# Where VectorE's masking and row maximum stand in each step of a two-layer graph attention kernel

## The chip, the core and the metric

The kernel runs on one core of one Trainium2 chip. The metric is the device time of one execution in microseconds (us), as the median of several runs. The engines are named as the profile names them: PE is TensorE (PEld its weight loads), DVE is VectorE, ACT is ScalarE, POOL is GpSimd, SP is SyncE, which here only issues DMAs.

## What is computed

There are 16 graphs of 512 nodes with 384 features, and two layers. Each layer is a norm with a ReLU, then attention with 12 heads of width 32 under a bias from the adjacency, and a residual. Cut to what matters:

```python
h = maximum(layernorm(x), 0)                       # 512 x 384 for each graph
# layer 0
s = (q @ k.T) / sqrt(32) + beta * adj;  s = where(adj > 0, s, -9e15)
x = x + softmax(s) @ v
# layer 1, on a fresh h of the new x
s = (q @ k.T) / sqrt(384) + 2 * adj                # rows that are all zero give probability 0
x = x + (softmax(s) @ v) @ Wo.T + bo
```

## The kernel before

The work goes layer by layer, and within a layer graph by graph. A graph is 48 **steps**: step n is head u = n // 4 and row tile t = n % 4, that is 128 query rows by 512 keys. Every engine has its own program, a walk over graphs and steps (`walk`, `job`), and the programs meet only at semaphores. Each engine does its own instructions strictly in the order written, so the order is written out by hand, as lags in steps behind the scores (lines 51 to 64).

What happens to tile n, with the names that the rows use:

- **Scores.** At the head of step n PE multiplies q and k of the head into one of two PSUM banks (`s_ps`, L908). It first waits until the masking of tile n-2 is done, which frees the bank.
- **Masking and row maximum.** DVE reads `s_ps` and the bias and writes the negated masked scores (`masked`, four slots) and the row's negated maximum (`neg_max`) in one custom instruction and a short readout (both L806). It waits for the scores of step n, and for the softmax of tile n-4.
- **Softmax.** ACT does the exponential with the row sum (`probs`, L618) as soon as the row maximum is there.
- **Transpose.** In step n+2 PE turns `probs` into one of two PSUM banks (`t_ps`, four matmuls of 128 columns, L925). So in step n+1 it turns tile n-1, into the bank that tile n-3 had. For this it waits until tile n-3 has been copied out, by whichever engine copies that tile:

```python
before = n - T_BANKS
if by_act(before % STEPS):
    wait(pe, act_copied, of.count(len(tiles_of[True]), copies(True, before + 1)))
else:
    wait(pe, dve_copied, of.count(len(tiles_of[False]), copies(False, before + 1)))
```

- **Copy.** The turned tile goes to SBUF (`pt`). ACT copies (L606) the even tiles of layer 0 and two of three in layer 1; DVE copies (L788) the odd tiles of layer 0 and those with n % 3 == 2 in layer 1. DVE's copy of tile n-3 stands in DVE's step n (`LAG_DVE_COPY = 3`). So DVE copies at the even steps of layer 0 and at the steps with n % 3 == 2 of layer 1.
- **Weighing.** At the lags of `LAG_WEIGH` PE multiplies the copied tiles of four heads with v (`o_ps`, L877). These fall in steps 3, 5, 7, 9, then 19 to 25 and 35 to 41, the odd ones; the first of each four waits for all 16 copies of its group.

Around this PE does **side tasks** behind the transpose of a step: q, k and v of later heads and of the next graph, turned rows of h and of the output, the projection of layer 1 (`m_ps`, three banks, planned by `side_tasks`). Of most of them ACT takes the upper half in the next step, and DVE takes the **lower half** (`lower_part`) two steps after the task's last step: L657 or L662 for q and k, L649 for h, L652 for the attention rows, L642 for v and L634 for the projection of layer 1. The lower half frees the task's bank for PE.

A step of DVE's `job` before the change is, in this order: lower halves, statistics of the next graph's rows (L669, steps 4 to 7), output factors (`out_rows`: L722, L728, L737, L757, at steps 10, 13, 15 and 16 and 32 steps later each), in layer 1 the row totals (L779, every fourth step), the copy of tile n-3, and then the masking of tile n.

Of the kernel before, what the change touches and what calls it, by code (L numbers as in the profile page):

```python
# [28 lines left out]
ALU = mybir.AluOpType  # L29
# [6 lines left out]
T = N // P  # L36
# [3 lines left out]
STEPS = H * T  # L40
# [3 lines left out]
BIG = 3.0e38  # L44
# [53 lines left out]
def wait(eng, sem, value):  # L98

    if value > 0:  # L100
        eng.wait_ge(sem, value)
# [69 lines left out]
def layer_pass(nc, layer, x_in, adj, w_in, b_in, beta, x_out):  # L171

    first = layer == 0
# [6 lines left out]
    moments_step = stats_steps[-1] + 1  # L180
# [4 lines left out]
    scale = {n: 1.0 for n in names}  # L185
    scale["q"] = float(np.float32(HD ** -0.5)) if first else float(np.float32(D ** -0.5)) / 2
    negate = -1.0 if first else -2.0
# [11 lines left out]
    with ctx:  # L199
        def sb(name, shape, dt=F32):  # L200
            return ctx.enter_context(nc.sbuf_tensor(f"{name}_{layer}", shape, dt))

        def psum(name, shape):
            return ctx.enter_context(nc.psum_tensor(f"{name}_{layer}", shape, F32))

        def sem(name):
            return ctx.enter_context(nc.semaphore(f"{name}_{layer}"))
# [3 lines left out]
        bias = sb("bias", [P, 2, T, N])  # L211
# [8 lines left out]
        masked = sb("masked", [P, 4, N])  # L220
# [3 lines left out]
        neg_max = sb("neg_max", [P, 2, H, T])  # L224
# [14 lines left out]
        else:  # L239
# [12 lines left out]
        s_ps, t_ps, m_ps = (psum(n, [P, b, N]) for n, b in (("s_ps", 2), ("t_ps", T_BANKS), ("m_ps", M_BANKS)))  # L252
# [7 lines left out]
        adj_loaded = [sem(f"adj_loaded{s}") for s in range(2)]  # L260
        stacked = [[sem(f"stacked{s}{j}") for j in range(GH)] for s in range(2)]
        scores_done, masked_done, probs_done, turned = (
            sem(n) for n in ("scores_done", "masked_done", "probs_done", "turned"))
# [7 lines left out]
        if first:  # L271
            bias_steps, bias_done, updated = sem("bias_steps"), sem("bias_done"), sem("updated")
        else:
            halved, folded, total_done, size_done, kept_done = (
                sem(n) for n in ("halved", "folded", "total_done", "size_done", "kept_done"))
# [4 lines left out]
        def bank_of(kind, k):  # L280
            return side[place[kind, k]][4]
# [13 lines left out]
        def tasks_at(step, graph, which):  # L295

            if step < 0:
                step, graph = step + STEPS, graph.prev()
                if not graph.exists():

                    return
            for steps, kind, k, off, _ in side:
                of = Graph(graph.c + off)
                if of.exists() and (step in steps if which is None else step == steps[which]):
                    yield kind, k, of, steps

        def tile_of(step, graph, lag):

            n, g = step - lag, graph
            while n < 0:  # L310
                n, g = n + STEPS, g.prev()
            return (g, n) if n < STEPS and g.exists() else None

        def group_of(step, graph, lag):

            at = tile_of(step, graph, lag)
            if at and at[1] % GT == 0:
                return at[0], at[1] // GT
            return None

        def free_slot(eng, graph, u):

            wait(eng, weighed, graph.count(G * T, T * ((u - PT_SLOTS) // GH + 1)))
# [302 lines left out]
        def _(dve):  # L626
# [39 lines left out]
            def statistics(g, t):  # L666

                dve.wait_ge(next_loaded[t], g.count(16, 16))
                nc.vector.bn_stats(stat[:, t, :], x_next[:, t, :]).then_inc(stat_done, 1)  # L669

            def moments_wait(g):

                dve.wait_ge(stat_done, g.count(T, T))
                wait(dve, ln_steps, g.count(LN_STEPS, 0))

            def moments():
                for t in range(T):
                    last = nc.vector.bn_aggr(mean_var[:, t, :], stat[:, t, :])
                last.then_inc(mv_done, 1)
# [78 lines left out]

            def job(g, steps):
                for step in steps:  # L760
                    for kind, k, of, _ in tasks_at(step - 2, g, -1):
                        if kind != "turn_out" and not (first and kind == "value"):
                            lower_part(kind, k, of, bank_of(kind, k))
                    if g.exists() and g.next().exists():
                        if step in stats_steps:
                            statistics(g.next(), stats_steps.index(step))
                        if step == moments_step:
                            moments_wait(g.next())
                    for stage, lag in enumerate((LAG_COPY, LAG_OUT, LAG_NORM)):
                        at = group_of(step, g, lag)  # L770
                        if at:
                            out_rows(*at, stage)
                    if not first:
                        at = tile_of(step, g, LAG_TOTAL)
                        if at and at[1] % T == 0:
                            of, u = at[0], at[1] // T

                            dve.wait_ge(folded, of.count(3 * H, 3 * u + 3))
                            nc.vector.tensor_reduce(total[:, of.slot(), u, :], halves[:, u % 2, :, 0:N // 16], AX.X,  # L779
                                                    ALU.add).then_inc(total_done, 1)  # L780
                    at = tile_of(step, g, LAG_DVE_COPY)
                    if at and not by_act(at[1]):
                        of, n = at
                        u, t = n // T, n % T

                        dve.wait_ge(turned, of.count(STEPS, n + 1))
                        free_slot(dve, of, u)
                        nc.vector.tensor_copy(pt[:, u % PT_SLOTS, :, t * P:(t + 1) * P],  # L788
                                              t_ps[:, n % T_BANKS, :].rearrange("p (c q) -> p c q", c=T)
                                              ).then_inc(dve_copied, 1)  # L790
                    if g.exists():
                        n = step
                        u, t = n // T, n % T

                        dve.wait_ge(scores_done, g.count(STEPS, n + 1))
                        if n == 0 and not (g.c == 0):
                            if first:
                                dve.wait_ge(bias_done, g.count(T, T))
                            else:
                                dve.wait_ge(adj_loaded[g.slot()], g.slot_count(16))  # L800
                        wait(dve, probs_done, g.count(STEPS, n - 3))
                        if not first:
                            wait(dve, halved, g.count(STEPS, n - 3))

                        dve.nop(nofuse=True)
                        nc.vector.tensor_tensor_reduce(  # L806
                            out=masked[:, n % 4, :], in0=s_ps[:, n % 2, :], in1=bias[:, g.slot(), t, :], scale=negate,
                            scalar=BIG, op0=ALU.add, op1=ALU.min, accum_out=neg_max[:, g.slot(), u, t:t + 1]
                        ).then_inc(masked_done, 1)
                        if step == moments_step and g.next().exists():  # L810
                            moments()

            walk(dve, head, job)


# [148 lines left out]
```

## Time and profile before

| what | value |
|---|---|
| median of 3 runs | 2441.2 us (2439.71 to 2441.24) |
| the profiled execution | 2440.71 us, its span 2438.9 us |
| busy share PE, DVE, ACT, POOL | 96%, 79%, 81%, 64% |
| one graph of layer 0, of layer 1 | 68.9 us, 77.6 us |

The profile shows one execution. Its own time is 1.8 us above its span, and 0.5 us below the median of the runs. The graphs repeat: of 15 graphs in a row of a layer each takes the same time to within 0.15 us, so one graph of each layer stands for all. A matmul's record ends at a modelled time, and records of neighbouring matmuls overlap, so PE's busy share hides short waits; the starts of PE's instructions tell more. An instruction of DVE or ACT starts about 0.08 us before the record of the one ahead of it ends, when nothing is waited for.

### The profile page before, as it was taken

How to read it: one execution, taken by the hardware profiler on the slowest of the kernel's cores; microseconds unless marked ns; L12 is line 12 of the kernel's file. 1: busy time of each engine (PE TensorE's matmuls, PEld its weight loads, DVE VectorE, ACT ScalarE, POOL GpSimd, SP SyncE). 2: the span in 40 equal slices, each digit the busy share in tenths (PEclk: the TensorE clock that was granted, in tenths of full speed). 3: DMA queues.
4: the chain of work that ended last, by engine and by line, in shares of the span. 5: the costliest groups of instructions: out<-in, count | busy, mean ns of one | idle time of the engine just before them, and what ended most of it. 6: DMA issues, size and time to landing. Idle time of an engine off the chain costs nothing.

```text
span 2438.9 us, 52577 instructions
## 1 busy us (share of the span) xinstructions
PE 2336.6 (96%) x15168; PEld 1681.8 (69%) x15168; DVE 1923.3 (79%) x4968; ACT 1978.6 (81%) x4648; POOL 1564.8 (64%) x2014
## 2 busy tenths in 40 slices
PE   6999999999999999996799999999999999999997
PEld 4677677676677676773567777776776777767775
DVE  4888888888888888876578787877888787887876
ACT  4888888888888888885588887888878888788875
POOL 6333443433434443412599998899988999899986
PEclk9999999999999999998899999999999999999999
DMA  5444444544544445433344244533544244433432
GB/s 158 109 115 112 126 111 129 132 111 109 132 112 117 120 111 135 125 83 108 95 122 110 63 123 109 135 78 83 135 109 130 59 108 119 125 104 69 124 79 66
DMA packets 168810, 268.24 MB, mean 110 GB/s; under 512 B 26192, under 2 KB 78416, under 8 KB 168528
## 3 DMA queue, kind: packets, MB, share of 16 engines
q1 hardware_dynamic: 168528, 264.87, 41.7%
q8 instruction: 129, 2.11, 0.4%
q14 instruction: 153, 1.25, 0.2%
HBM read 88.61 MB, written 25.17 MB: 47 GB/s over the span
## 4 chain that ended last, share of the span: by engine, by line
PE 45%; ACT 3%; issue 2%; POOL 2%; DVE 1%; SPq 0%; DMA 0%; DVEq 0%; ACTq 0%; POOLq 0%
PE m_ps L822 16%; PE t_ps L925 14%; PE o_ps L877 7%; PE s_ps L908 6%; ACT probs L618 1%; PE m_ps L860 1%; PE m_ps L838 1%; POOL halves L495 1%; POOL halves L500 1%; PE m_ps L833 1%; ACT h L537 0%; DVE pt L788 0%; ACT pt L606 0%; ACT at_hi L549 0%; SPq L372 0%
## 5 line engine op out<-in xcount | busy, mean ns | idle before, releaser
L806 DVE CUSTOM_DVE_ANT_0 masked<-s_ps,bias 128x512 f32<-128x512 f32 x1536 | 1050.2, 686 | 281.9 <-PE s_ps L908 241.1
L618 ACT ACTIVATE probs<-masked,neg_max 128x512 f32<-128x512 f32 x1536 | 1105.4, 720 | 180.4 <-DVE neg_max L806 167.3
L925 PEld LDWEIGHTS t_ps<-ident,probs 128*128 128x128 f32 x6144 | 723.7, 141 | 506.6 <-ACT probs L618 309.1
L925 PE MATMUL t_ps<-ident,probs 128*128 128x128 f32 x6144 | 953.7, 277 | 40.1 <-ACT probs L618 24.9
L606 ACT ACTIVATE pt<-t_ps 128x512 f32<-128x512 f32 x896 | 531.8, 594 | 194.7 <-PE t_ps L925 184.1
L908 PE MATMUL s_ps<-qk_stack 96*128 96x512 f32 x1536 | 666.3, 434 | 8.0 <-DVE neg_max L806 8.0
L495 POOL TENSOR_TENSOR halves<-masked 128x256 f32<-128x256 f32 x768 | 547.1, 733 | 93.0 <-DVE neg_max L806 75.5
L788 DVE COPY pt<-t_ps 128x512 f32<-128x512 f32 x640 | 438.3, 685 | 89.0 <-PE t_ps L925 87.8
L500 POOL TENSOR_TENSOR halves<-halves 128x512 f32<-128x512 f32 (+2 forms) x576 | 475.7, 826 | 45.2
L877 PE MATMUL o_ps<-pt,v_sb 128*32 128x512 f32 x3072 | 407.9, 604 | 1.7 <-issue 1.7
L486 POOL TENSOR_TENSOR x<-x,update 128x512 f32<-128x512 f32 x48 | 61.7, 1286 | 526.6 <-DVE update L757 526.6
L908 PEld LDWEIGHTS s_ps<-qk_stack 96*128 96x128 f32 x1536 | 290.5, 189 | 35.1 <-DVE neg_max L806 8.2
L618 ACT ACTIVATION_READ_ACCUMULATOR probs<-masked,neg_max 128x1 f32 x1536 | 293.4, 191 | 0.0
L822 PE MATMUL m_ps<-wv_hi,ht_hi 128*128 128x384 f32 x384 | 148.2, 386 | 3.2 <-DVE wv_lo L684 3.2
L877 PEld LDWEIGHTS o_ps<-pt,v_sb 128*32 128x32 f32 x3072 | 61.4, 108 | 118.0 <-issue 101.4
L822 PE MATMUL m_ps<-ht_hi,wq_hi 128*128 128x512 f32 x288 | 129.1, 448 | 6.9 <-DVE wo_lo L684 4.4
L822 PE MATMUL m_ps<-ht_hi,wk_hi 128*128 128x512 f32 x288 | 135.2, 469 | 0.0
L477 POOL TENSOR_TENSOR x<-x,row_bias 128x384 f32<-128x384 f32 x128 | 127.5, 1011 | 11.8 <-DMA x<-in_x_dram 10.9
L822 PE MATMUL m_ps<-wv_hi,ht_lo 128*128 128x384 f32 x384 | 133.5, 348 | 0.0
L822 PE MATMUL m_ps<-wv_lo,ht_hi 128*128 128x384 f32 x384 | 129.4, 337 | 0.0
L806 DVE DVE_READ_ACCUMULATOR2_ANT neg_max<- 128x1 f32 x1536 | 126.8, 83 | 0.0
L468 POOL TENSOR_SCALAR hole<-bias 128x512 f32<-128x512 f32 x64 | 123.2, 1924 | 5.4
(76 smaller groups left out, 2845.0 us busy)
## 6 DMA issues: line engine op xcount, KB each, us to landing
qk_stack<-qk_parts SPq DMA_DIRECT2D x1152, 128.0 KB, 2.4
bias<-in_adj_dram SPq DMA_DIRECT2D x32, 1024.0 KB, 8.2
x_next<-in_x_dram SPq DMA_DIRECT2D x64, 192.0 KB, 3.1
x<-in_x_dram SPq DMA_DIRECT2D x64, 192.0 KB, 3.0
between_dram<-x SPq DMA_DIRECT2D x64, 192.0 KB, 2.1
x_next<-between_dram SPq DMA_DIRECT2D x64, 192.0 KB, 3.3
x<-between_dram SPq DMA_DIRECT2D x64, 192.0 KB, 3.1
out_dram<-x SPq DMA_DIRECT2D x64, 192.0 KB, 4.0
```

Of the source, the lines that this page charges most:

```text
L468: nc.gpsimd.tensor_scalar(hole[:], tile, 0.0, MASKED, ALU.is_le, ALU.mult).then_inc(bias_steps, 1)
L477: nc.gpsimd.tensor_tensor(x_sb[:, t], x_sb[:, t], row_bias[:], ALU.add).then_inc(biased, 1)
L495: nc.gpsimd.tensor_tensor(halves[:, u % 2, t, :], masked[:, n % 4, 0:N // 2], masked[:, n % 4, N // 2:N], ALU.add).then_inc(halved, 1)
L500: nc.gpsimd.tensor_tensor(halves[:, u % 2, :, 0:w], halves[:, u % 2, :, 0:w], halves[:, u % 2, :, w:2 * w], ALU.add).then_inc(folded, 1)
L606: nc.scalar.activation(pt[:, u % PT_SLOTS, :, t * P:(t + 1) * P], t_ps[:, n % T_BANKS, :].rearrange("p (c q) -> p c q", c=T), ACT.Copy).th ...
L618: nc.scalar.activation(probs[:, n % 4, :], masked[:, n % 4, :], ACT.Exp, bias=neg_max[:, g.slot(), u, t:t + 1], scale=-1.0, accum_out=sums ...
L788: nc.vector.tensor_copy(pt[:, u % PT_SLOTS, :, t * P:(t + 1) * P], t_ps[:, n % T_BANKS, :].rearrange("p (c q) -> p c q", c=T)).then_inc(dv ...
L806: nc.vector.tensor_tensor_reduce(out=masked[:, n % 4, :], in0=s_ps[:, n % 2, :], in1=bias[:, g.slot(), t, :], scale=negate, scalar=BIG, op ...
L822: last = nc.tensor.matmul(out, *terms[n], start=n == 0, stop=n == len(terms) - 1)
L877: last = nc.tensor.matmul(o_ps[j * HD:(j + 1) * HD, :], v_sb[:, g.c % V_SLOTS, c, u * HD:(u + 1) * HD], pt[:, u % PT_SLOTS, c, :], start=c ...
L908: nc.tensor.matmul(s_ps[:, n % 2, :], qk_stack[:, slot, 0, j, t * P:(t + 1) * P], qk_stack[:, slot, 1, j, :], start=True, stop=True).then_ ...
L925: last = nc.tensor.transpose(t_ps[:, n % T_BANKS, c * P:(c + 1) * P], probs[:, n % 4, c * P:(c + 1) * P], ident[:])
```

## The change

In DVE's `job` the block that masks tile n and takes its row maximum moves from the end of the step to its head. The lower halves, the statistics, the output factors, the row totals and the copy of tile n-3 follow behind it. `moments()`, which stood behind the masking at step 8, now stands behind the copy of that step. No other engine's program is touched.

```diff
             def job(g, steps):
                 for step in steps:
+                    if g.exists():
+                        n = step
+                        u, t = n // T, n % T
+
+                        dve.wait_ge(scores_done, g.count(STEPS, n + 1))
...
+                        wait(dve, probs_done, g.count(STEPS, n - 3))
...
+                        nc.vector.tensor_tensor_reduce(
+                            out=masked[:, n % 4, :], in0=s_ps[:, n % 2, :], in1=bias[:, g.slot(), t, :], scale=negate,
+                            scalar=BIG, op0=ALU.add, op1=ALU.min, accum_out=neg_max[:, g.slot(), u, t:t + 1]
+                        ).then_inc(masked_done, 1)
                     for kind, k, of, _ in tasks_at(step - 2, g, -1):
                         if kind != "turn_out" and not (first and kind == "value"):
                             lower_part(kind, k, of, bank_of(kind, k))
...
                                               ).then_inc(dve_copied, 1)
-                    if g.exists():
-                        n = step
-                        u, t = n // T, n % T
-
-                        dve.wait_ge(scores_done, g.count(STEPS, n + 1))
...
-                        if step == moments_step and g.next().exists():
-                            moments()
+
+                    if g.exists() and step == moments_step and g.next().exists():
+                        moments()
```

Two places on DVE show it. The first is steps 32 to 34 of a graph of layer 0. L657 is the lower half due at step 32, the two copies are those of tiles 29 and 31, due at steps 32 and 34. In the kernel before they stand so:

```order
L657 SCALAR_TENSOR_TENSOR qk_parts<-m_ps,qk_bias,qk_parts 128x512
L788 COPY pt<-t_ps 128x4x128
L806 ISA masked,neg_max<-s_ps,bias 128x512
L806 ISA neg_max 128x1
L806 ISA masked,neg_max<-s_ps,bias 128x512
L806 ISA neg_max 128x1
L788 COPY pt<-t_ps 128x4x128
L806 ISA masked,neg_max<-s_ps,bias 128x512
```

The masks here are of tiles 32, 33 and 34. In the changed kernel the same place, which begins with the mask of tile 32, reads:

```order
L776 ISA masked,neg_max<-s_ps,bias 128x512
L776 ISA neg_max 128x1
L657 SCALAR_TENSOR_TENSOR qk_parts<-m_ps,qk_bias,qk_parts 128x512
L807 COPY pt<-t_ps 128x4x128
L776 ISA masked,neg_max<-s_ps,bias 128x512
L776 ISA neg_max 128x1
L776 ISA masked,neg_max<-s_ps,bias 128x512
L776 ISA neg_max 128x1
L807 COPY pt<-t_ps 128x4x128
```

The lower half and the copy of tile 29 now stand behind the mask of tile 32, and the copy of tile 31 behind that of tile 34.

The second place is step 29 of a graph of layer 1, with the output factor `kept` (L737) and the copy of tile 26. The kernel before, from the mask of tile 28 to that of tile 29:

```order
L806 ISA masked,neg_max<-s_ps,bias 128x512
L806 ISA neg_max 128x1
L737 SCALAR_TENSOR_TENSOR kept<-size,rsum 128x16
L788 COPY pt<-t_ps 128x4x128
L806 ISA masked,neg_max<-s_ps,bias 128x512
L806 ISA neg_max 128x1
```

The changed kernel, from the mask of tile 29 to that of tile 30:

```order
L776 ISA masked,neg_max<-s_ps,bias 128x512
L776 ISA neg_max 128x1
L737 SCALAR_TENSOR_TENSOR kept<-size,rsum 128x16
L807 COPY pt<-t_ps 128x4x128
L776 ISA masked,neg_max<-s_ps,bias 128x512
L776 ISA neg_max 128x1
```

The rows read alike, but the mask ahead of the factor and the copy is now that of the same step, 29, and no longer that of step 28.

## Rows read from the trace of the kernel before

**Rows 1.** The page: span, and busy time, share, instructions of engines.

```profile
span 2438.9 us, 52577 instructions
...
PE 2336.6 (96%) x15168; PEld 1681.8 (69%) x15168; DVE 1923.3 (79%) x4968; ACT 1978.6 (81%) x4648; POOL 1564.8 (64%) x2014
```

**Rows 2.** Busy by stretch: graph of layer 0, layer boundary, graph of layer 1.

```profile
core 0: us, PE busy (x) PEld busy (x) DVE busy (x) ACT busy (x) POOL busy (x), PEclk, DMA share, GB/s
242.40:311.30 68.90, 68.28 (x451) 48.48 (x451) 57.24 (x145) 59.77 (x142) 27.21 (x29) 1.00 0.45 120
1070.00:1177.00 107.00, 78.11 (x476) 51.03 (x475) 64.53 (x152) 65.92 (x147) 14.93 (x23) 0.87 0.37 105
1487.20:1564.80 77.60, 76.31 (x499) 55.81 (x498) 62.34 (x166) 63.20 (x150) 70.19 (x98) 1.00 0.41 104
```

**Rows 3.** Waits, whole span: engine, line <- releaser: us total, times, longest us.

```profile
DVE masked L806 <- PE s_ps L908: 241.1, 439, 2.2
...
PE t_ps L925 <- DVE pt L788: 14.6, 20, 1.5
```

**Rows 4.** Timeline of DVE, layer 0, steps 12 to 14: start us, us, instruction.

```profile
604.38 0.69 DVE L788 COPY pt<-t_ps 128x512 f32<-128x512 f32 x1
605.13 0.69 DVE L806 CUSTOM_DVE_ANT_0 masked<-s_ps,bias 128x512 f32<-128x512 f32 x1
...
606.27 0.69 DVE L806 CUSTOM_DVE_ANT_0 masked<-s_ps,bias 128x512 f32<-128x512 f32 x1 [0.44 <-PE s_ps L908]
...
606.89 0.69 DVE L788 COPY pt<-t_ps 128x512 f32<-128x512 f32 x1
607.85 0.69 DVE L806 CUSTOM_DVE_ANT_0 masked<-s_ps,bias 128x512 f32<-128x512 f32 x1 [0.28 <-ACT probs L618]
```

**Rows 5.** Timeline of PE, the same steps 12 to 14 of layer 0.

```profile
604.57 0.39 PE L908 MATMUL s_ps<-qk_stack 96*128 96x512 f32 x1
...
605.70 0.40 PE L908 MATMUL s_ps<-qk_stack 96*128 96x512 f32 x1
605.93 0.60 PE L925 MATMUL t_ps<-ident,probs 128*128 128x128 f32 x4
...
607.19 0.49 PE L908 MATMUL s_ps<-qk_stack 96*128 96x512 f32 x1
```

**Rows 6.** DVE's groups by line: busy us, mean ns | idle before, releasers.

```profile
L657 DVE SCALAR_TENSOR_TENSOR qk_parts<-m_ps,qk_bias,qk_parts 128x512 fp32r<-128x512 f32 x96 | 72.1, 751 | 25.7 <-ACT qk_parts L560 20.2
...
L669 DVE BATCH_NORM_STATS2 stat<-x_next 128x6 f32<-128x384 f32 x128 | 70.7, 554 | 14.1 <-DMA x_next<-between_dram 8.8 <-DMA x_next<-in_x_dram 5.3
L662 DVE TENSOR_TENSOR qk_parts<-m_ps,qk_parts 128x512 fp32r<-128x512 f32 x96 | 66.2, 690 | 23.6 <-ACT qk_parts L563 23.1
L779 DVE TENSOR_REDUCE total<-halves 128x4 f32<-128x128 f32 x192 | 53.3, 278 | 23.7 <-POOL halves L500 23.6
...
L642 DVE TENSOR_TENSOR v_sb<-m_ps,v_bias 128x384 f32<-128x384 f32 x64 | 35.4, 553 | 0.0
...
L737 DVE SCALAR_TENSOR_TENSOR kept<-size,rsum 128x16 f32<-128x16 f32 x48 | 33.4, 696 | 0.0
...
L722 DVE RECIPROCAL rsum<-sums 128x16 f32<-128x16 f32 x96 | 23.7, 247 | 0.0
```

**Rows 7.** Timeline of PE, layer 0, steps 32 to 35.

```profile
633.62 0.40 PE L908 MATMUL s_ps<-qk_stack 96*128 96x512 f32 x1
...
635.23 0.60 PE L925 MATMUL t_ps<-ident,probs 128*128 128x128 f32 x4
...
636.37 0.39 PE L908 MATMUL s_ps<-qk_stack 96*128 96x512 f32 x1
...
637.89 1.07 PE L877 MATMUL o_ps<-pt,v_sb 128*32 128x512 f32 x8
```

**Rows 8.** Timeline of DVE, layer 1, step 26: the copy of tile 23.

```profile
1840.72 0.68 DVE L788 COPY pt<-t_ps 128x512 f32<-128x512 f32 x1
```

**Rows 9.** Timeline of PE, layer 1, step 27: the transpose that waits for it.

```profile
1841.55 0.63 PE L925 MATMUL t_ps<-ident,probs 128*128 128x128 f32 x4 [0.76 <-DVE pt L788]
```

More of the change, by code:

```diff
@@ L760, in job @@
                 for step in steps:
+                    if g.exists():
+                        n = step
+                        u, t = n // T, n % T
+                        dve.wait_ge(scores_done, g.count(STEPS, n + 1))
+                        if n == 0 and not (g.c == 0):
+                            if first:
+                                dve.wait_ge(bias_done, g.count(T, T))
+                            else:
+                                dve.wait_ge(adj_loaded[g.slot()], g.slot_count(16))
+                        wait(dve, probs_done, g.count(STEPS, n - 3))
+                        if not first:
+                            wait(dve, halved, g.count(STEPS, n - 3))
+                        dve.nop(nofuse=True)
+                        nc.vector.tensor_tensor_reduce(
+                            out=masked[:, n % 4, :], in0=s_ps[:, n % 2, :], in1=bias[:, g.slot(), t, :], scale=negate,
+                            scalar=BIG, op0=ALU.add, op1=ALU.min, accum_out=neg_max[:, g.slot(), u, t:t + 1]
+                        ).then_inc(masked_done, 1)
                     for kind, k, of, _ in tasks_at(step - 2, g, -1):
@@ L790, in job @@
                                               ).then_inc(dve_copied, 1)
-                    if g.exists():
-                        n = step
-                        u, t = n // T, n % T
-                        dve.wait_ge(scores_done, g.count(STEPS, n + 1))
[L796 to L809, printed above, removed]
-                        if step == moments_step and g.next().exists():
-                            moments()
+                    if g.exists() and step == moments_step and g.next().exists():
+                        moments()
             walk(dve, head, job)
```

## The prediction

> **What bounds the kernel now.** I read the page first, then the busy time of single graphs, the waits, and last the starts on PE and DVE step by step. The page shows PE at 96% and DVE at 79% [rows 1]. One graph in the middle of each layer shows the same without start and end: PE is busy 68.28 of 68.90 us in layer 0 and 76.31 of 77.60 us in layer 1, at the full granted clock, while DVE has 57.24 and 62.34 us of work [rows 2]. So PE sets the pace. It lacks 0.62 and 1.29 us per graph; by the starts of its instructions against the same pair elsewhere it waits somewhat longer, some 1.1 and 2.1 us, since modelled record ends hide a part. If all waits vanished, the 31 steady graphs would give back about 50 us, and no order on DVE can give more.
>
> The waits show the other side. DVE's masking waits 241.1 us in all for scores of PE [rows 3], that is, DVE arrives early and PE late. PE waits for DVE's copies only 20 times, 14.6 us in all [rows 3]: today the copy is done well before PE wants its bank. What matters is how well. In step 12 of layer 0 the copy of tile 9 starts at 604.38 and the mask of tile 12 follows at 605.13 [rows 4]; the scores of step 12 started at 604.57, and the transpose of tile 11, which needs the bank that this copy frees, at 605.93 [rows 5]. The copy lies beside the scores, ahead of the mask, and is done 0.86 us before it is needed.
>
> **The change, part by part.** It adds and removes no work. It moves every lower half, factor, statistic, total and copy of a step behind that step's mask, and the mask waits for that step's scores. So the copy of tile n-3 can no longer run before the scores of step n. It has to fit between the scores of step n and the transpose of step n+1.
>
> The chain has four links, each read from rows.
> (a) Scores to mask: 604.57 to 605.13 is 0.56 us; where the scores follow a transpose they start earlier beside it, and the link is 0.66 us (607.19 to 607.85) [rows 4, 5].
> (b) Mask to the next instruction on DVE: 606.27 to 606.89, 0.62 us [rows 4].
> (c) What stands between mask and copy. A duration less the overlap of 0.07 to 0.08 us that (b) shows against the record of 0.69 us [rows 4]: L657 0.67, L662 and the factors of its width 0.61, L669, L642 and other halves of 384 columns 0.47, L737 0.62, L722 0.16, L779 0.20 us [rows 6].
> (d) Copy to transpose when PE waits for it: 1840.72 to 1841.55, 0.83 us [rows 8, 9].
> Without (c) the transpose of step n+1 can start no earlier than 2.01 us after the scores of step n (0.56 + 0.62 + 0.83), or 2.11 us with the longer link. Today it starts 1.36 us after them at step 12 [rows 5] and 1.61 us at step 32 [rows 7]. The difference is a new wait on PE, the engine that sets the pace, and nothing hides it: the rest of step n+1 and all later steps stand behind the transpose on PE.
>
> I laid this chain against PE's starts for all 24 copies of a graph of layer 0 and all 16 of layer 1; the pairs of steps 12 and 32 stand in the rows, the others are read likewise. Where step n+1 holds a weighing, its 1 us of matmuls stands ahead of the transpose and mostly covers the chain (2.6 us or more until the transpose for most).
>
> Layer 0, per graph (2.01 or 2.11, plus what stands between, less today's distance): step 0, 0.98 (L657, today 1.70); step 4, 1.17 (L657 and L669, today 2.08); step 10, 0.75 (L722, today 1.52); step 12, 0.65; step 14, 0.65 (today 1.46); step 16, 0.61 (L657, today 2.07); step 20, 0.70 (L657, today 2.08); step 26, 1.28 (L722, today 0.99); step 30, 0.19; step 32, 1.07 (L657, today 1.61); steps 42, 44 and 46, 0.58, 0.40 and 0.42; steps 22, 24 and 40 together 0.09. Two more waits come in front of the weighing that needs all 16 copies of its group: at step 35 the weighing starts 1.52 us after the scores of step 34 (636.37 to 637.89 [rows 7]) and would have to wait until 2.01, 0.49 us; at step 3 the same gives 0.30 us. Sum 10.3 us. Of PE's old waits 1.1 us (steps 6, 27 and 28, softmax late) fall away, since PE now arrives later. Net 9.2 us per graph.
>
> Layer 1, per graph: step 5, 0.43; 11, 0.43 (L779); 14, 0.88 (L642, today 1.60); 17, 1.20 (L662, today 1.52); 23, 0.46; 26, 0.45 on top of today's wait of [rows 9]; 29, 1.30 (L737, today 1.43); 32, 0.40; 35, 0.76; 44, 0.57; 47, 0.99 (factor and L779); weighing of step 3, 0.31; and 0.39 at step 31, where the projection wants a bank that a lower half, now behind the mask of step 30, frees later. Sum 8.6 us, less 1.2 us of old waits (steps 26, 28, 30 and 31). Net 7.4 us.
>
> Other edges of the move I cost at nothing. The lower halves of q and k come one mask (0.62 us) later, but the stacking by DMA that waits for them on SP's queue is due 12 steps later; the banks they free are wanted one step later at the closest, and only the place at step 31 comes out short. The row totals wait for POOL, and standing later they wait less. ACT gets its masks no later than today relative to PE, so its softmax stays ahead. `moments()` moves behind one copy, 0.6 us in a chain whose result is due nine steps later. If that cover were gone, each would cost at most one mask a graph, 0.6 us times 31, 19 us.
>
> Start and end of each layer have fewer of these steps, so I count 15.5 graphs of each: 15.5 x (9.2 + 7.4) = 257 us. The profiled execution took 2440.7 us, half a microsecond under the median of 2441.2 us; the sum is 2698 us.
>
> **The rivals.** First, what stands between mask and copy (c) is hidden, and only the bare chain is paid. Without (c) the sums are about 6.0 and 3.3 us, net 4.9 and 2.1, in all 109 us: 2550 us. For it speaks that a step which waits gives DVE time in the next one; against it, that DVE runs strictly in the order written, and in that order (c) lies between the same scores and the same transpose.
>
> Second, the opposite side: not slower. The masks come earlier, at steps where a lower half or a copy stood ahead of them, so the softmax is earlier and PE's 50 us of old waits go, with no new ones. It gives 2391 to 2441 us. It decides at one point: the distance from scores to the next transpose would have to be 2.0 us or more at nearly all copies. It is 1.36 and 1.61 us in the rows [rows 5, 7], and only the steps ahead of a weighing reach it. The Trainium skill (Perfetto Trace Analysis, Optimization Strategy) says to find what the most contended engine waits for and to let those dependencies start sooner; by that rule the earlier mask is a gain of up to those 50 us. The trace bears out that the mask would start sooner, and shows that the copy, which PE waits for as well, would start later by more.
>
> Third, worse: the many short waits cost PE its clock. The granted clock is 1.00 in both steady graphs with waits of 0.76 us in them, and 0.87 only at the layer boundary, where PE was busy 78 of 107 us [rows 2, 9]. If a tenth of PE's 2336.6 us of busy time [rows 1] fell to the lower of the two levels, 1.2 instead of 2.4 GHz, it would take twice as long there, some 234 us more: 2930 us. The Trainium skill (TensorE: Matmul & The Clock Gate, A second HAM failure mode: psum-queue depth-cycling) tells of a kernel in which frequent short idle times between groups of matmuls let the clock swing between its levels. With PE busy for nearly nine tenths of the time I give it little.
>
> **How the numbers follow.** The forecast, each term about as sized, has 0.82. The first rival has 0.10, the clock or another chain on top 0.05, not slower 0.03. The range is that of the forecast: at the lower end a quarter of the sum is covered (257 less 65, 2633 us), at the upper end none of the old waits falls away and every small edge is paid (15.5 x 2.3 = 36 and 19 us, 2753 us). The range leaves out 0.18. A measurement of this kernel can tell about 0.2% from no change; faster by more than that has 0.02, within it 0.01, slower 0.97.
>
> **What would show it.** In the profile after, PE's waits for DVE's copies grow from 14.6 us to some 200 us or more, spread over every graph, and the ones for the softmax shrink. A graph takes some 78 us in layer 0 and 85 us in layer 1. In step 12 of layer 0 the transpose starts 2.0 us after the scores instead of 1.4, in step 32 2.7 instead of 1.6. The masking follows the scores by 0.56 to 0.66 us nearly everywhere, and DVE's wait for scores grows. Wrong it would be if a graph kept its length, or grew by less than 5 us: then the copy is not what PE waits for. If the clock fell below 0.95 in a steady graph, the third rival is at work.

## The result, and the profile after

The changed kernel takes 2706.71 us (median of 5 runs, 2705.46 to 2710.75), the kernel before 2441.2 us. The ratio is 1.1092, with a 95% interval of 1.1077 to 1.1107. The forecast was 2698 us.

The page of the changed kernel, its span and its engines, beside [rows 1]:

```profile
span 2703.6 us, 52577 instructions
...
PE 2381.9 (88%) x15168; PEld 1667.3 (62%) x15168; DVE 1902.0 (70%) x4968; ACT 1980.7 (73%) x4648; POOL 1567.1 (58%) x2014
```

The work is the same: as many instructions on every engine. DVE is busy for 1902.0 us against 1923.3, in a longer span, and PE's share falls from 96 to 88%. PE's busy time is 45 us higher for the same instructions, so PE's rows show less idle time than the loss in the span; the starts of its instructions tell more. One graph of each layer, by the busy time in a stretch, beside [rows 2]:

```profile
273.00:351.20 78.20, 70.22 (x454) 48.05 (x458) 56.80 (x145) 60.41 (x144) 27.75 (x30) 1.00 0.40 105
1497.10:1582.60 85.50, 77.53 (x502) 55.42 (x498) 61.57 (x167) 63.07 (x149) 70.30 (x97) 1.00 0.37 97
```

A graph of layer 0 now takes about 78 us instead of 68.9, and one of layer 1 about 85.4 instead of 77.6, and PE stands idle for 8 us in each, where it lacked 0.6 and 1.3 us. The granted clock stays at 1.00. The waits of the changed kernel name what PE waits for, beside [rows 3]:

```profile
DVE masked L776 <- PE s_ps L909: 670.5, 789, 2.1
...
PE t_ps L926 <- DVE pt L807: 245.0, 369, 2.1
...
PE t_ps L926 <- ACT probs L618: 3.5, 7, 1.0
```

The wait for the softmax in the kernel before:

```profile
PE t_ps L925 <- ACT probs L618: 24.9, 64, 1.5
```

PE's waits for DVE's copies go from 20 with 14.6 us to 369 with 245.0 us, 230 us more, while the span grew by 264.7 us. Those for the softmax shrink from 24.9 to 3.5 us. DVE's masking waits for PE's scores for 670.5 us, where it waited 241.1 us: PE and DVE now wait for each other in turn, and both stand idle more. The chain of the forecast can be followed in one pair of steps: steps 12 and 13 of layer 0, DVE and then PE, beside [rows 4, 5]:

```profile
677.99 0.69 DVE L776 CUSTOM_DVE_ANT_0 masked<-s_ps,bias 128x512 f32<-128x512 f32 x1 [1.28 <-PE s_ps L909]
...
678.60 0.68 DVE L807 COPY pt<-t_ps 128x512 f32<-128x512 f32 x1
679.21 0.68 DVE L776 CUSTOM_DVE_ANT_0 masked<-s_ps,bias 128x512 f32<-128x512 f32 x1
```

```profile
677.41 0.40 PE L909 MATMUL s_ps<-qk_stack 96*128 96x512 f32 x1
...
678.56 0.39 PE L909 MATMUL s_ps<-qk_stack 96*128 96x512 f32 x1
679.43 0.63 PE L926 MATMUL t_ps<-ident,probs 128*128 128x128 f32 x4 [0.48 <-DVE pt L807]
```

From the scores (677.41) to the mask it is 0.58 us, to the copy 0.61 more, to the transpose 0.83 more: 2.02 us, where the kernel before took 1.36. The copy of tile 9, which used to run ahead of the mask and beside the scores, now stands on the path. At step 32 the lower half L657 stands between mask and copy as well; DVE, then PE, beside [rows 7]:

```profile
710.18 0.69 DVE L776 CUSTOM_DVE_ANT_0 masked<-s_ps,bias 128x512 f32<-128x512 f32 x1 [0.27 <-ACT probs L618]
...
710.80 0.75 DVE L657 SCALAR_TENSOR_TENSOR qk_parts<-m_ps,qk_bias,qk_parts 128x512 fp32r<-128x512 f32 x1
711.46 0.68 DVE L807 COPY pt<-t_ps 128x512 f32<-128x512 f32 x1
```

```profile
709.61 0.40 PE L909 MATMUL s_ps<-qk_stack 96*128 96x512 f32 x1
...
712.29 0.52 PE L926 MATMUL t_ps<-ident,probs 128*128 128x128 f32 x3 [0.91 <-DVE pt L807]
```

2.68 us from scores to transpose, where it was 1.61.

### The profile page after: what moved, and what is told of

It is laid out like the page before. It is cut to its first block, busy times and chain, and to the rows that moved or that the text cites. A ratio compares the mean times of both kernels' runs of the same rounds, so it can differ in the third digit from the quotient of the medians.

```text
span 2703.6 us, 52577 instructions
## 1 busy us (share of the span) xinstructions
PE 2381.9 (88%) x15168; PEld 1667.3 (62%) x15168; DVE 1902.0 (70%) x4968; ACT 1980.7 (73%) x4648; POOL 1567.1 (58%) x2014
## 4 chain that ended last, share of the span: by engine, by line
PE 34%; DVE 10%; issue 6%; POOL 1%; ACT 1%; DVEq 1%; SPq 0%; DMA 0%; POOLq 0%; ACTq 0%
PE m_ps L823 12%; PE t_ps L926 10%; PE o_ps L878 5%; PE s_ps L909 5%; DVE pt L807 4%; DVE masked L776 1%; DVE qk_parts L662 1%; DVE neg_max L776 1%; PE m_ps L839 1%; DVE x L634 1%; PE m_ps L861 1%; POOL halves L495 0%; POOL halves L500 0%; PE m_ps L834 0%; DVE total L798 0%
## 5 line engine op out<-in xcount | busy, mean ns | idle before, releaser
L776 DVE CUSTOM_DVE_ANT_0 masked<-s_ps,bias 128x512 f32<-128x512 f32 x1536 | 1055.0, 687 | 718.7 <-PE s_ps L909 670.5
L926 PEld LDWEIGHTS t_ps<-ident,probs 128*128 128x128 f32 x6144 | 705.2, 140 | 772.5 <-ACT probs L618 438.4
L926 PE MATMUL t_ps<-ident,probs 128*128 128x128 f32 x6144 | 953.6, 277 | 249.0 <-DVE pt L807 245.0
```

Source lines behind the costliest of these rows:

```text
L776: nc.vector.tensor_tensor_reduce(out=masked[:, n % 4, :], in0=s_ps[:, n % 2, :], in1=bias[:, g.slot(), t, :], scale=negate, scalar=BIG, op ...
L926: last = nc.tensor.transpose(t_ps[:, n % T_BANKS, c * P:(c + 1) * P], probs[:, n % 4, c * P:(c + 1) * P], ident[:])
```

## The experiments

Two theories were set against each other. Theory one: the copy behind the mask is the cause, through the chain scores, mask, what stands between, copy, transpose. Theory two: the lower halves and factors, late by one mask, are what PE waits for. A third question was whether what stands between mask and copy is paid in full.

**Only the copy put back.** The changed kernel, with the copy at the head of the step again:

```diff
                 for step in steps:
+                    at = tile_of(step, g, LAG_DVE_COPY)
+                    if at and not by_act(at[1]):
...
+                                              ).then_inc(dve_copied, 1)
                     if g.exists():
...
-                    at = tile_of(step, g, LAG_DVE_COPY)
-                    if at and not by_act(at[1]):
...
-                                              ).then_inc(dve_copied, 1)
```

> The changed kernel with one thing put back: the copy of tile n-3 stands at the head of the step again, ahead of the mask; lower halves, statistics, factors and totals stay behind the mask. Theory one (the copy behind the mask is what costs): the new waits of PE for the copies, 245 us, go; the time is 2425 to 2455 us, and PE waits for DVE's copies less than 20 us. A small plus is possible at step 31 of layer 1 (0.4 to 0.6 us per graph, the bank that a lower half frees), a small minus where the copy no longer stands behind a lower half that waits for ACT (step 26 of layer 1, 0.9 us per graph at most). Theory two (the lower halves and factors, late by one mask, are what PE waits for): the time stays above 2650 us.

It takes 2439.04 us, 0.999 of the kernel before (0.9981 to 0.9999). All 265 us are gone with the place of one instruction, although the lower halves, statistics and factors still stand behind the mask. The wait row for the copies in this kernel:

```profile
PE t_ps L925 <- DVE pt L768: 1.9, 4, 0.7
```

Theory two falls. The small effects are instructive. By the starts of PE's scores a graph of layer 0 is 0.35 us shorter than in the kernel before (68.59 us), and a graph of layer 1 is 0.37 us longer (77.95 us). In layer 1 the old wait at step 27 (0.76 us in [rows 9]) is gone, and step 27 is 0.83 us shorter, but step 28 is 0.84 us longer: there PE waits for ACT instead. PE in step 28, and ACT ahead of it, in this kernel:

```profile
1839.25 0.40 PE L908 MATMUL s_ps<-qk_stack 96*128 96x512 f32 x1
1840.69 0.66 PE L925 MATMUL t_ps<-ident,probs 128*128 128x128 f32 x4 [1.04 <-ACT probs L618]
```

```profile
1838.34 0.52 ACT L544 ACTIVATE ht_hi<-m_ps 128x384 fp32r<-128x384 f32 x1
1838.71 0.74 ACT L537 ACTIVATE h<-x_next,shift,rstd 128x384 f32<-128x384 f32 x1
1839.31 0.63 ACT L606 ACTIVATE pt<-t_ps 128x512 f32<-128x512 f32 x1
1839.79 0.76 ACT L618 ACTIVATE probs<-masked,neg_max 128x512 f32<-128x512 f32 x1
```

ACT works without a gap here, so a mask that is ready sooner is of no use to it. The loss in layer 1 is at step 31, where the prediction had placed one. DVE and PE there:

```profile
1844.08 0.69 DVE L786 CUSTOM_DVE_ANT_0 masked<-s_ps,bias 128x512 f32<-128x512 f32 x1 [0.30 <-PE s_ps L908]
...
1844.70 0.55 DVE L634 TENSOR_TENSOR x<-m_ps,x 128x384 f32<-128x384 f32 x1
1845.17 0.55 DVE L649 TENSOR_TENSOR ht_lo<-m_ps,ht_hi 128x384 fp32r<-128x384 f32 x1
```

```profile
1844.62 0.66 PE L925 MATMUL t_ps<-ident,probs 128*128 128x128 f32 x4
1845.77 0.45 PE L822 MATMUL m_ps<-wo_hi,at_hi 128*128 128x384 f32 x1 [0.49 <-DVE ht_lo L649]
```

The projection wants the bank that L649 frees, and L649 now stands behind the mask of step 30 and a residual addition.

**Only the copy moved.** The kernel before, with lower halves, statistics, factors and totals left ahead of the mask and the copy put behind it:

```diff
-                    at = tile_of(step, g, LAG_DVE_COPY)
...
                     if g.exists():
...
                         ).then_inc(masked_done, 1)
+                    at = tile_of(step, g, LAG_DVE_COPY)
...
```

> The kernel before with only the copy moved: lower halves, statistics, factors and totals stay ahead of the mask, the copy of tile n-3 goes behind it. Theory one, the chain scores, mask, copy, transpose with what stands between mask and copy paid in full: here nothing stands between, but a lower half ahead of the mask delays the mask at some steps, so 6.9 us per graph of layer 0 and 4.2 us of layer 1 of new waits, less 1.1 and 1.0 us of old ones: 15.5 x 8.9 = 138 us, 2579 us, 2550 to 2610. Its rival (what stands between mask and copy does not count): the same as the changed kernel, 2690 to 2720 us. Theory two (lower halves): 2441 us.

It takes 2573.68 us (1.0539, 1.0524 to 1.0553): 132 us over the kernel before and 133 us under the changed one. In step 12 nothing stood between mask and copy in either, and the chain is the same, DVE and PE of this kernel:

```profile
648.94 0.69 DVE L796 CUSTOM_DVE_ANT_0 masked<-s_ps,bias 128x512 f32<-128x512 f32 x1 [1.28 <-PE s_ps L909]
...
649.55 0.69 DVE L807 COPY pt<-t_ps 128x512 f32<-128x512 f32 x1
```

```profile
648.37 0.39 PE L909 MATMUL s_ps<-qk_stack 96*128 96x512 f32 x1
...
650.39 0.63 PE L926 MATMUL t_ps<-ident,probs 128*128 128x128 f32 x4 [0.49 <-DVE pt L807]
```

Again 2.02 us. So about half of the loss comes with the copy behind the mask alone, which is the bare chain, and about half with what the change put between mask and copy. A graph grows by 5.4 us in layer 0 and 2.7 us in layer 1; worked out were 5.8 and 3.2.

**A longer copy in either order.** Each copy of DVE is made in four pieces of 128 columns:

```diff
-                        nc.vector.tensor_copy(pt[:, u % PT_SLOTS, :, t * P:(t + 1) * P],
...
+                        for c in range(T):
+                            last = nc.vector.tensor_copy(pt[:, u % PT_SLOTS, c, t * P:(t + 1) * P],
+                                                         t_ps[:, n % T_BANKS, c * P:(c + 1) * P])
+                        last.then_inc(dve_copied, 1)
```

In the changed kernel:

> The changed kernel with each copy of DVE made by four instructions of 128 columns in place of one of 512, which makes the copy longer by d (to be read from the starts, 0.05 to 0.4 us). Theory one: the chain is exposed at 19 of 24 copies of a graph of layer 0 and at 13 of 16 of layer 1, so the time grows by 15.5 x 32 x d = 496 d over 2707 us (d = 0.2: about 100 us). If PE were bound otherwise the growth is near zero.

In the kernel before:

> The kernel before with the same four-part copy, so the same d per copy and the same added work on DVE. Theory one: the copy ends 0.4 to 0.9 us before PE wants its bank at most steps, so a longer copy is hidden; the time grows by less than a quarter of what the changed kernel grows by, less than 30 us for d = 0.2. If DVE's mere load were the limit, both kernels grow by the same.

The four pieces take 0.79 us from the first start to the start of what follows, DVE in step 12 of the changed kernel with four pieces:

```profile
705.89 0.88 DVE L808 COPY pt<-t_ps 128x128 f32<-128x128 f32 x4
706.68 0.68 DVE L776 CUSTOM_DVE_ANT_0 masked<-s_ps,bias 128x512 f32<-128x512 f32 x1
```

One copy takes 0.60 us (median over all, by the same measure), so d is 0.19 us, and 496 x 0.19 is 94 us. The changed kernel with four pieces takes 2807.03 us, 100 us more than without; a graph of layer 0 grows by 3.5 us (19 x 0.19 is 3.6), one of layer 1 by 2.5 us (13 x 0.19 is 2.5). In the old order the same 0.19 us at the same 640 copies cost 19 us (2460.16 us, 1.0075, 1.0062 to 1.0089). The copy is on the path in one order and mostly hidden in the other; load on DVE alone is not what binds.

The wait rows of the changed kernel with four pieces seem to say something else, for its waits for the copies are only 20 us more than without, and those for the softmax 54 us more:

```profile
PE t_ps L927 <- DVE pt L808: 265.5, 288, 2.3
...
PE t_ps L927 <- ACT probs L618: 58.0, 108, 1.7
```

Most of the latter stand at six places of a graph, such as steps 13 and 15 of layer 0. At each of the six the copy still ended last, 0.15 us before the transpose started, and the softmax 1.4 to 2.7 us before it. So these are waits for the copy too, put down to the wrong engine.

**A version that beats both.** The copy first, then the mask, then the rest, and one exception for the bank of step 31:

```diff
+            def early(kind, k):
+                return not first and kind == "turn_h" and k == T - 1
...
+                    for kind, k, of, _ in tasks_at(step - 2, g, -1):
+                        if early(kind, k):
+                            lower_part(kind, k, of, bank_of(kind, k))
                     if g.exists():
...
-                        if kind != "turn_out" and not (first and kind == "value"):
+                        if kind != "turn_out" and not (first and kind == "value") and not early(kind, k):
```

> The kernel with the copy at the head of the step, then the mask, then the rest, and one exception in layer 1: the lower half of the last turned rows of h (the one that frees PE's bank at step 31) stands between the copy and the mask. In the run with the copy first the granted order cost PE 0.8 us per graph of layer 1 at step 31, and everything else there summed to a gain. Theory: that wait goes, a part comes back as the old softmax wait (0.2 us), so layer 1 falls from 77.95 to about 77.2 us per graph, layer 0 stays at 68.6, and the time is 2439 less 15.5 x 0.75 = 2427 us (2422 to 2434). The rival, that the late masks and not the bank limit step 31: layer 1 stays within 0.2 us of 77.95 and the time at 2436 to 2442 us.

It takes 2424.76 us, 0.9932 of the kernel before (0.9919 to 0.9946), 17 us less. A graph of layer 1 falls to 77.15 us, 0.80 less than with the copy first alone, 0.78 of it at step 31. DVE and PE there:

```profile
1834.20 0.54 DVE L649 TENSOR_TENSOR ht_lo<-m_ps,ht_hi 128x384 fp32r<-128x384 f32 x1
1834.67 0.67 DVE L792 CUSTOM_DVE_ANT_0 masked<-s_ps,bias 128x512 f32<-128x512 f32 x1
```

```profile
1835.10 0.66 PE L931 MATMUL t_ps<-ident,probs 128*128 128x128 f32 x4
1835.51 0.42 PE L828 MATMUL m_ps<-wo_hi,at_hi 128*128 128x384 f32 x1
```

The projection follows the transpose at once. The order of copy, mask and rest is worth 0.7% here. It also moves the copy ahead of the lower halves, and no run has the earlier mask without that, so what the earlier mask alone is worth is not shown. In the trace the copy's move gains nothing on balance, as step 28 of layer 1 takes back what step 27 gives; the gain stands where PE waited for the softmax, above all at step 31 of layer 1 (0.35 us a graph in the kernel before, none here).

## Where the prediction held and where it missed, point by point

- **What bounds.** PE set the pace before, and the experiments bear it out. The four pieces add about 122 us on DVE in either order (640 x 0.19); 100 us of it reached the time where the copy stood on the chain to PE, and 19 us where it did not.
- **The chain.** 2.01 us was worked out for a bare step; 2.02 us was measured at step 12 in two kernels. With L657 it is 2.68 us at step 32, as worked out.
- **The terms of layer 0**, by the growth of the step behind that of the copy (mean of 14 graphs), with the forecast behind: copy of step 0, 1.08 (0.98); 4, 1.12 (1.17); 10, 0.71 (0.75); 12, 0.67 (0.65); 14, 0.67 (0.65); 16, 0.64 (0.61); 20, 0.75 (0.70); 32, 1.09 (1.07); 34, 0.44 (0.49); 42, 0.55 (0.58). At step 26 the distance from scores to transpose grew by 1.21 (1.28), but the step behind it by 0.99, as an old wait fell away there. With it the old waits that fell away, at steps 6, 27 and 28, were 1.2 us (1.1). In all 9.1 us per graph against 9.2.
- **The terms of layer 1**: step 14, 0.91 (0.88); 17, 1.20 (1.20); 35, 0.79 (0.76); 47, 1.00 (0.99), but step 5, 0.58 (0.43), and step 23, 0.56 (0.46), were sized too low, and the one with L737 at step 29 too high: the distance grew by 1.17, not 1.30, for L737 took 0.53 us there on the mean, where the forecast used 0.70. In all 7.85 us per graph against 7.4. With 15.5 graphs this is 263 us; the medians differ by 265.5 us. Misses of either sign cancel in part, so the total of 257 us is nearer than some of its terms are.
- **The cost of the other edges.** Only the bank at step 31 showed, as forecast. In the changed kernel step 31 is 0.17 us shorter than before, as an old wait fell away there too; with only the copy moved, and the lower half still ahead of the mask, it is 0.57 us shorter. So the bank cost 0.41 us there, against 0.39 forecast. It cost 0.8 us in the run with the copy first, where nothing else delayed PE there. The statement that the masks come no later for ACT missed: behind a copy, a lower half and a statistic the mask of the following odd step is late (step 5 of layer 0: 2.32 us after its scores, 1.80 before). The transpose of that tile comes two steps later and had the time: its distance to the scores of its step stayed the same to 0.01 us. That the masks would follow the scores by 0.56 to 0.66 us "nearly everywhere" holds at most of the steps with a copy, not behind them.
- **The rivals.** That what stands between is hidden (2550 us) is refuted by the run with only the copy moved: 2573.68 us without it, 2706.71 us with it. Not slower needs the copy out of the chain: the last version is then faster by 17 us, of the 50 us that PE's waits allowed. The largest wait that stays is 1.06 us a graph at step 28 of layer 1, where ACT works without a gap. The rule of the Trainium skill (Perfetto Trace Analysis, Optimization Strategy) that was weighed there, to let the dependencies of the most contended engine start sooner, agrees with the runs only if it is asked of each of PE's waits: the change served the mask and hurt the copy. The granted clock did not fall: it is 1.00 in both steady graphs, with PE waiting for the copies 369 times in the whole run.

## What to carry to other kernels

On an engine that works strictly in order, ask of each instruction which event it can start after, and never put one that is due soon behind one that waits for a later event. A release of a buffer that the pace-setting engine wants in the next step belongs ahead of work that waits for that engine's current step, even if it is not the step's main work. To price such a move, add the links from the event to the release and lay them against the distance that the trace shows today, step by step: only the steps with too little distance cost anything.

## What the runs showed of the hardware that was not expected

The factor L737 has only 16 elements in each partition, reads two tiles of SBUF, and yet took 0.70 us on the mean in [rows 6]. Its mean changes with the order alone: in the changed kernel, and then in the kernel with the copy first,

```profile
L737 DVE SCALAR_TENSOR_TENSOR kept<-size,rsum 128x16 f32<-128x16 f32 x48 | 26.3, 548 | 0.0
```

```profile
L737 DVE SCALAR_TENSOR_TENSOR kept<-size,rsum 128x16 f32<-128x16 f32 x48 | 10.2, 213 | 0.0
```

In the trace it ends with an instruction of POOL that was running when it started: 47 of the 48 instances in the kernel before end 0.03 to 0.05 us after it. In the changed kernel 34 do, and the other 14, and the one of the kernel before, take 0.17 us. In step 29 of layer 1 of the changed kernel, DVE and POOL:

```profile
2053.47 0.59 DVE L737 SCALAR_TENSOR_TENSOR kept<-size,rsum 128x16 f32<-128x16 f32 x1
```

```profile
2053.29 1.41 POOL L495 TENSOR_TENSOR halves<-masked 128x256 f32<-128x256 f32 x2
```

POOL's row holds two instructions of about 0.73 us; the first ends at 2054.02, and L737 ends at 2054.06. The Trainium skill (SBUF — State Buffer, Summary: rules for kernel authors) says that a VectorE instruction with two SBUF inputs and a GpSimd instruction that reads SBUF block each other: the second to issue waits until the first is finished. The rows agree. No run tried it by itself, with POOL's work moved away, so it is read from the traces and not shown by an experiment. How long so small an instruction takes goes here with what POOL is doing, 0.17 to 0.99 us in the changed kernel, and where it stands on the chain that is its price.
